# Two fewer units of lead for the score maxima, other slots for the auxiliary bank, and routing spread over 22 slots

**Profiler page.** One profiled execution on the slowest core, in us unless ns is written; L12 is line 12 of the kernel. 1 busy time (PEld: TensorE's weight loads), 2 busy tenths in 40 slices (PEclk: granted clock), 3 DMA queues, 4 the chain that ended last, 5 costly groups with the idle time before them and its releaser, 6 DMA issues.

```text
span 861.4 us, 12085 instructions
## 1 busy us (share of the span) xinstructions
PE 817.8 (95%) x4184; PEld 495.1 (57%) x4184; DVE 485.0 (56%) x764; ACT 409.0 (47%) x606; POOL 553.9 (64%) x347
## 2 busy tenths in 40 slices
PE   6787889999999999999999999999999999999996
PEld 5454444555555554556888888755555555555543
DVE  5989677656556565653333333356556565655302
ACT  4442324555545555554443443445455555554552
POOL 2470643989999999991444445476849486584960
PEclk9996799999999999999999999999999999999998
DMA  9930000111111111113666776513102120000120
GB/s 242 168 109 2 2 0 8 42 42 48 57 36 54 37 52 42 48 38 114 193 191 191 199 202 195 148 34 63 34 6 39 26 49 17 14 13 3 39 60 27
DMA packets 62963, 62.07 MB, mean 72 GB/s; under 512 B 10551, under 2 KB 47287, under 8 KB 62871
## 3 DMA queue, kind: packets, MB, share of 16 engines
q1 hardware_dynamic: 48504, 43.54, 20.4%
q0 software_dynamic: 5696, 13.58, 6.2%
q10 hardware_dynamic: 8704, 4.20, 1.8%
HBM read 41.89 MB, written 18.88 MB: 71 GB/s over the span
## 4 chain that ended last, share of the span: by engine, by line
PE 84%; DVE 8%; DMA 4%; ACT 2%; issue 1%; SPq 1%; DVEq 0%; ACTq 0%
PE ps L1128 16%; PE ps L1142 14%; PE ps L1165 14%; PE ps L1129 13%; PE ps L1208 6%; PE ps L1199 6%; PE ps L1088 5%; DVE mcol L958 3%; DMA xg<-x_sorted 3%; PE ps L1054 2%; PE ps L1095 1%; PE ps L1191 1%; ACT probs L627 1%; PE ps L1022 1%; PE ps L1217 1%
## 5 line engine op out<-in xcount | busy, mean ns | idle before, releaser
L958 DVE TENSOR_REDUCE mcol<-ps 128x1 f32<-128x1024 f32 x256 | 312.9, 1224 | 210.2 <-PE ps L1165 209.7
L627 ACT ACTIVATE probs<-ps 128x1024 f32<-128x1024 f32 x256 | 260.1, 1024 | 271.0 <-PE ps L1129 267.6
L462 POOL TENSOR_TENSOR psum<-psum,probs 128x1024 f32<-128x1024 f32 x120 | 285.4, 2434 | 5.8 <-ACT probs L627 4.9
L1128 PE MATMUL ps<-q_hh,k_lh 128*128 128x512 f32 x512 | 221.6, 433 | 0.0
L1129 PE MATMUL ps<-q_l,k_h 67*128 67x512 f32 x512 | 205.4, 401 | 0.0
L1165 PE MATMUL ps<-k_lh,q_hh 128*128 128x512 f32 x512 | 172.5, 420 | 18.6 <-DVE mcol L958 14.6
L1128 PEld LDWEIGHTS ps<-q_hh,k_lh 128*128 128x128 f32 x512 | 98.2, 192 | 137.4 <-ACT probs L627 97.3
L462 POOL TENSOR_TENSOR psum<-probs 128x1024 f32<-128x1024 f32 x32 | 78.0, 2448 | 142.3 <-PE ps L1088 103.2
L1142 PE MATMUL ps<-probs,ckv 128*32 128x512 f32 x1024 | 138.9, 615 | 2.4 <-ACT probs L627 2.4
L487 POOL DMA_INDIRECT y_of_tokens<-y_out,dst_of x78 | 74.7, 958 | 97.5 <-DVE y_out L904 85.6
L1165 PEld LDWEIGHTS ps<-k_lh,q_hh 128*128 128x128 f32 x512 | 85.5, 197 | 68.5 <-issue 59.8
(11 more groups left out here) (143 smaller groups left out, 519.6 us busy)
## 6 DMA issues: line engine op xcount, KB each, us to landing
w_t<-w SPq DMA_DIRECT2D x39, 258.5 KB, 3.2
w_t<-w SPq DMA_DIRECT2D x39, 256.0 KB, 2.8
x_sorted<-zero_row SPq DMA_DIRECT2D x1, 5070.0 KB, 35.9
xg<-x_sorted SPq DMA_DIRECT2D x39, 130.0 KB, 2.8
stage<-x_normalised ACTq DMA_DIRECT2D x32, 128.0 KB, 2.2
acc<-y_of_tokens POOLq DMA_DIRECT2D x8, 512.0 KB, 6.0
packed_w<-reciprocals SPq DMA_DIRECT2D x15, 256.0 KB
acc<-x SPq DMA_DIRECT2D x4, 512.0 KB, 7.0
```

The costliest lines, as they stand in the source:

```text
L462: pool.tensor_tensor(psum[:, pair, :], before, probs[:, u % PROBS, :], ALU.add).then_inc(pool_added, 1)
L627: act.activation(probs[:, u % PROBS, :], sc[u % 2], ACT.Exp, scale=SCALE).then_inc(probs_ready, 1)
L958: dve.reduce_max(mcol[:, m // BLOCK % 2, m % BLOCK:m % BLOCK + 1], sc[1] if early_max(m) else mx, AX.X).then_inc(max_done, 1)
L1128: pe.matmul(sc[u % 2][:, here], k_lh[:, at:at + P], q_hh[:, q, :], start=True, stop=False)
```

**Timings so far.**

| | before |
|---|---|
| median of 3 runs | 857.12 us |
| the profiled execution, its time | 863.25 us |
| its span | 861.4 us |
| TensorE matmuls, busy | 817.8 us (95%) |
| VectorE, busy | 485.0 us (56%) |
| ScalarE, busy | 409.0 us (47%) |
| GpSimd, busy | 553.9 us (64%) |
| one reduction of maxima (VectorE) | 1224 ns, 256 of them |
| one addition of probabilities (GpSimd) | 2434 ns |
| matmul, busy in tenths, first 10 of 40 slices | 6 7 8 7 8 8 9 9 9 9 |
| granted TensorE clock, first 10 of 40 slices | 9 9 9 6 7 9 9 9 9 9 |

**Task.**

```python
xn = layernorm(x)
c_q, c_kv = xn @ W_DQ + b_DQ, xn @ W_DKV + b_DKV
q = concat(c_q @ W_UQ + b_UQ, c_q @ W_QR + b_QR)        # 8 heads, 128 + 32
k = concat(c_kv @ W_UK + b_UK, xn @ W_KR + b_KR)
attn = softmax(q @ k.T / sqrt(160))
a = (attn @ (c_kv @ W_UV + b_UV)) @ W_O + b_O
top_w, top_idx = top_k(xn @ gate_w, 2); top_w = softmax(top_w)
f = sum over the 2 experts of top_w * (gelu(xn @ w1[e] + b1[e]) @ w2[e] + b2[e])
out = x + a + f
```

**Patch.** The maxima run 20 units ahead in place of 22. The uses of the auxiliary bank get other slots, with the last block's set by itself. The routing's 14 steps, which ran in slots 0 to 2 and 9 to 19, run in the slots of a table, from 1 to 22; rows are dispatched from slot 28 on in place of 24. GpSimd scales a block's context in slot 1 of the block after next, in place of slot 14 of the next. ScalarE loads the exponentials' table with an activation of a spare element in the last slot of the lead-in, and takes the routing's own exponential in slot 7 in place of 3.

```diff
--- before.py
+++ after.py
@@ -34,14 +34,14 @@
 NBLOCKS = NHEADS // GROUP * NC
 BLOCK = 2 * KT
 UNITS = NBLOCKS * BLOCK
-LEAD = BLOCK + 6
+LEAD = BLOCK + 4
 PROBS = 8
 RING = 10
 EXPERTS_AT = 8 * BLOCK
 ADDED = 6
 STAGED = 4
 ROW = D + 2
-DISPATCH_AT = 24
+DISPATCH_AT = 28
 PARTED = 4
 W2_ROW = FT * D + FT + 1
 NOWHERE = TOPK * NTOK
@@ -75,12 +75,12 @@
 def aux_in_slot(u):
 
     b, s = u // BLOCK, u % BLOCK
-    use = {1: ("query", b + 1, 3), 3: ("sums", b - 1, 0), 5: ("bias", b + 1, 0), 7: ("query", b + 2, 0),
-           10: ("max", b + 1, 0), 11: ("query", b + 2, 1), 13: ("out", b - 2, 0), 15: ("query", b + 2, 2)}.get(s)
+    use = {1: ("query", b + 1, 2), 3: ("sums", b - 1, 0), 5: ("query", b + 1, 3), 7: ("bias", b + 1, 0),
+           9: ("query", b + 2, 0), 12: ("max", b + 1, 0), 13: ("query", b + 2, 1), 15: ("out", b - 2, 0)}.get(s)
+    if b == NBLOCKS - 1:
+        use = {3: ("sums", b - 1, 0), 9: ("out", b - 2, 0), 15: ("out", b - 1, 0)}.get(s)
     if u == 8:
         use = ("counts", 0, 0)
-    if u == UNITS - 1:
-        use = ("out", NBLOCKS - 2, 0)
     if u == EXPERTS_AT + 3:
         use = None
     return use if use and 0 <= use[1] < NBLOCKS else None
@@ -116,6 +116,9 @@
 
 FETCH_AT = {EXPERTS_AT + 2: (2, 0), EXPERTS_AT + 6: (3, 0), EXPERTS_AT + 14: (2, 1), EXPERTS_AT + 18: (3, 1),
             EXPERTS_AT + 40: (0, 0), EXPERTS_AT + 46: (1, 0), EXPERTS_AT + 56: (0, 1), EXPERTS_AT + 62: (1, 1)}
+
+
+ROUTE_AT = {1: 0, 3: 1, 6: 2, 9: 4, 10: 5, 12: 6, 13: 7, 14: 8, 16: 9, 17: 10, 18: 11, 20: 12, 21: 13, 22: 14}
 
 
 AUX_BEFORE = {use: n for n, use in enumerate(aux_uses())}
@@ -506,8 +509,10 @@
                     send_tiles()
                 if is_added(u):
                     add_probs(u)
-                if u >= BLOCK and u % BLOCK == 14:
-                    scale_context(u // BLOCK - 1)
+                if u >= 2 * BLOCK and u % BLOCK == 1:
+                    scale_context(u // BLOCK - 2)
+                if u == UNITS - 2:
+                    scale_context(NBLOCKS - 2)
                 at = u - DISPATCH_AT
                 if at >= 0 and at % 3 < TOPK and at // 3 < NT:
                     dispatch(at // 3 * TOPK + at % 3)
@@ -548,6 +553,8 @@
                     deviations(2)
                 if i == 2:
                     deviations(3)
+                if i == LEAD - 1:
+                    act.activation(spare[:, 1:2], spare[:, 0:1], ACT.Exp)
 
             act.wait_ge(prep_zeroed, 1)
             act.activation(spare[:, 1:2], spare[:, 0:1], ACT.Sqrt)
@@ -630,7 +637,7 @@
                 b, s = u // BLOCK, u % BLOCK
                 if u >= 0:
                     exponentials(u)
-                if u == 3:
+                if u == 7:
                     act.wait_ge(gap_ready, 1)
                     act.activation(first_w[:, 1, :], first_w[:, 0, :], ACT.Exp).then_inc(gap_exp, 1)
                 if b > 0 and s == 0 and u != EXPERTS_AT:
@@ -948,8 +955,6 @@
 
             def slot(u):
                 b, s = u // BLOCK, u % BLOCK
-                if u == 0:
-                    route(0)
                 if b > 0 and s == 10:
                     invert_sums(b - 1)
                 m = u + LEAD
@@ -964,10 +969,8 @@
                     max_rows(use[1])
                 if u < 0:
                     beside(u + LEAD)
-                if 0 <= u < 3:
-                    route(u + 1)
-                if 9 <= u < 20:
-                    route(u - 5)
+                if u in ROUTE_AT:
+                    route(ROUTE_AT[u])
 
             dve.wait_ge(rstd_ready, 2)
             normalise(2)
```

**After the run.** New time over old: 1.0207, so slower.

The changed kernel takes 875.3 us, the median of 4 runs (875.15 to 875.42), against 857.37 us (855.18 to 860.35) of the kernel before on the same chip: 1.0207 times the time, with a 95% interval of 1.0176 to 1.0238. It is 18 us slower; that it is slower is clear, that it is so by more than 2% is not. The profiled executions differ by less, 875.15 against 863.25 us, because the profiled one of before lies 5.9 us above its median. So the traces show where 12 of the 18 us arise, and medians are needed for sizes.

The account below looks back on a forecast made before the run. TensorE was taken to set the time nearly everywhere, except ahead of the first scores and in routing's slots. Gains of 1.5, 1, 3 and 2.5 us (-8), less 2.5 given back at the experts, made -5.5: 851.5 us, range 844.5 to 857.5.

Parts of the forecast that it names:

- Spreading the routing: Between 118 and 138 us: routing over 14 slots in place of 11 leaves about 2 of TensorE's 4.5 us idle, -2.5 us.
- The shorter lead and the early table: Lead-in: two units fewer give -1.5 us; the table's load leaving the path of the first exponential gives -1.
- Routing out of the first scores' slot and an earlier full clock: First slots of scores: no routing start where TensorE waited 1.69 us, full clock earlier; 3 of some 8 us gained.
- strongest way to the other side: Wait ahead of experts and 1 to 2 us stalls behind routing steps 0 and 2 halve TensorE's clock: 861 us; slower 0.08.
- The experts were to wait 2.5 us more: Ahead of the experts: last dispatch ends about 6 us later against TensorE's work, first rows 2 to 3 us late, +2.5 us.

**Why the prediction was wrong.**

**The main cause.** The kernel became 18 us slower because two-operand operations of VectorE's routing were moved into stretches in which GpSimd adds up probabilities, and there they wait until GpSimd lets them in. The largest single piece: a 128x8 subtraction that takes 0.16 us alone took 9.15 us behind the rest of one addition and three more, and TensorE waited 8.63 us for the maximum that stood behind it. With GpSimd's additions held back and every routing step left where the change put it, the subtraction took 0.16 us and the kernel 868.65 us in place of 875.3; with only the three last steps put late in the kernel before, the subtraction took 9.16 us and the kernel went from 859.57 to 871.64 us. For this piece both directions are shown. For the first three steps, moved from slots 0 and 1 to 1, 3 and 6, one is: moved back, the four operations that had taken 2.04 to 2.48 us took 0.42 or 0.43, and the kernel 9.6 us less.

**How the 18 us divide, by medians.** Taking the parts back one after the other from 875.3 us: routing steps 4 to 14 put back in slots 9 to 19 gave 7.05 us (868.25), rows dispatched from slot 24 again 2.5 us (865.75), steps 0 to 2 put back in slots 0 and 1 gave 9.6 us (856.15). What then was left of the change, with the shorter lead, the auxiliary bank's slots, the table's load and the later scaling, is 3.4 us faster than the 859.58 us of before beside it. The medians of one kernel differ by 2 us between occasions (857.37 and 859.57), so the pieces are good to about that.

**Spreading the routing was to gain 2.5 us: the step that failed.** The prediction took VectorE's time per operation as given and asked only how much work falls into a slot. Between slots 10 and 22, with GpSimd idle for most of that time, this held: the kernel after took 2.7 us less than before in the traces, and with its later steps back in slots 9 to 19 1.2 us less, so the spreading gave some 1.5 us there. But an operation's time depended on what GpSimd did beside it. The kernel before had already shown it: between operations of some 0.4 us, its trace has 2.65 us for one of step 2, and 1.96 us for a multiplication of 32 columns; the prediction passed over both:

```profile
87.74 2.65 DVE L833 TENSOR_TENSOR w_t<-w_t 128x256 f32<-128x256 f32 x1
...
116.87 1.96 DVE L846 TENSOR_TENSOR tags<-tags 128x32 f32<-128x32 f32 x1
```

And it did not ask what starts GpSimd: block 1's additions wait for block 0's sums in slot 19, so in the kernel after GpSimd stood idle from 121.42 to 140.99 us, and the steps there were safe, while those in slots 20 to 22 and, among block 0's additions, those in slots 3 and 6 were not. In place of a gain of 2.5 us the steps' new slots cost 7.05 us (steps 4 to 14) and 9.6 us (steps 0 to 2).

**Which operations are hit.** In the traces those with both operands in SBUF are held, and a `TENSOR_SCALAR` of 32 columns from SBUF to SBUF (0.46 to 1.27 us in seven kernels, each time over within 0.1 us of an addition's end), while the maxima, and additions with one operand in PSUM, took 1.22 and 0.67 us with GpSimd busy or idle. The Trainium skill, "SBUF — State Buffer", section "Who interferes with whom", says that a VectorE instruction with two SBUF inputs contends with a GpSimd instruction that reads SBUF, and that the pair of ports which the two engines share is an exclusive lock; the traces agree for the operations with two. The same page of the Trainium skill, section "Summary: rules for kernel authors", says that the second one to issue is blocked until the first finishes. As an estimate with this trace's additions of 2.4 us that is a wait of at most 2.4 us. The held operations of steps 1 and 2 agree (they stand for 2.04 to 2.44 us each); the 9.15 us do not, as three more additions began and ended in that time, and there the measurement decides.

**The shorter lead and the early table were to gain 2.5 us: right in mechanism, the size known only roughly.** The first exponential starts 3.09 us earlier in the trace of the kernel after, and 0.99 to 2.55 us earlier in the four others with the same lead-in; two traces of the old lead-in differ by 0.48 us. The load of 1.28 us lies ahead of the scores, and the first scores wait 1.68 us for the transfer of the maxima, as foreseen. With all routing steps and the dispatch back, the lead, the table, the bank's slots and the later scaling together made the kernel 3.4 us faster (0.9952 times the time, 0.9927 to 0.9977). None of these parts was run alone.

**Routing out of the first scores' slot and an earlier full clock were to gain 3 us: the gain isn't shown, and the steps' new slots cost more.** From 78 to 98 us the granted clock was 0.84 in place of 0.59. But the kernel before with only its last three routing steps late, which is the same program in that stretch, was granted 0.83 there: the 0.59 was that one trace's, and the prediction read a price from it. Routing step 2 in slot 6 then kept TensorE waiting 4.83 us, the clock from 98 to 118 us was 0.74, and the kernel lost 6.7 us between slots 7 and 10. The prediction named new stalls of 1 to 2 us behind steps 0 and 2 as its strongest way to the other side, with 861 us: the direction was right, but nothing in it was a wait for GpSimd, and the stall came out too small.

**The experts were to wait 2.5 us more: right in direction, too small.** TensorE waited 3.84 us for the first rows, and the trace loses 4.4 us across the experts. The later dispatch costs 2.5 us by medians, beside the bank's new slots. In the kernel before with only its last steps and the dispatch late TensorE waited no more than 1.29 us. The prediction took the last dispatch as what the request for the rows follows. In the kernel before it was not: the request went out 0.2 us after the last of the weights' loads ahead of it in the DMA queue. In the kernel after the queue did wait for the dispatched rows, 2.8 us. And there is a second part that the prediction did not count: the transfer of the maxima stands ahead of those loads in the queue and now starts two slots later; with dispatch back in slot 24 the queue waited for no rows, and TensorE still waited 2.29 us.

**What to carry to other kernels.**

Before an operation is moved to another slot, look at what GpSimd is doing there: a slot that is free by VectorE's own load can still be the worst place. Where operations in the trace take several times the usual for their shape, and end when a neighbour's instruction ends, each marks a wait for that neighbour, to be planned around by moving the operation or by holding the neighbour. A price read from one trace's granted clock needs a second trace of the same program: here the same stretch had 0.59 in one and 0.83 in the other. And a change of many parts is worth trying with its parts apart: here the lead, the bank, the table and the scaling together were worth 3.4 us, and were hidden under 19 us that the new slots of routing and dispatch cost.

**What the runs showed of the hardware.**

A VectorE operation that comes while GpSimd has several ready additions can be passed over at each boundary between them: the 128x8 subtraction waited through the rest of one addition and three more, 9.15 and 9.16 us in two kernels, and got in when GpSimd had to wait for TensorE's next scores, which themselves waited for VectorE. In slot 6 of the kernel after an operation of 256 columns did get in between two additions that also followed each other directly (one ended at 99.77 us, the next at 102.25 us): it was over at 100.06 us. What decides between the two isn't settled here.

The wait shows as busy time of the VectorE operation, not as idle time before it: the subtraction stands as 9.15 us of work where it takes 0.16 us alone.
